# Second expert layer of the first group as three bf16 products

## What was changed

For the first group, `second` takes three bf16 products per tile in place of one fp32 product: high times high, low times high, high times low. ScalarE makes the high parts of the second weights (`split2`) and of the hidden tile (`hid_hi`); VectorE makes the low part of the weights (`split2`), GpSimd that of the hidden tile (`hid_lo`). The parts lie in the space of the first weights and in the ring of four attention tiles, which the attention therefore takes over only after the group's second layers. The other groups stay in fp32. The order of all four engines is new.

```diff
+PARTED = (0,)
+SPLIT_STEPS = [(t, e, p) for t in PARTED for e in range(E) for p in range(STEPS[t])]
...
+        def w2_part(e, k):
+            return w_in[:, 0, e, :].bitcast(BF16)[:, k * FF:(k + 1) * FF]
+        def hid_part(t, e, p, k):
+            return pT[:, SPLIT_STEPS.index((t, e, p)) % PT_RING, :].bitcast(BF16)[:, 512 * k:512 * (k + 1)]
...
+            def hid_lo(t, e, p):                                    # GpSimd
+                pool.wait_ge(s["hid_hi"], SPLIT_STEPS.index((t, e, p)) + 1)
+                pool.tensor_tensor(hid_part(t, e, p, 1), hid[:, step_of(t, e, p) % HID_RING, :], hid_part(t, e, p, 0), ALU.subtract).then_inc(s["hid_lo"], 1)
...
+            def split2(e):                                          # VectorE
+                dve.wait_ge(s["w2_hi"], e + 1)
+                dve.tensor_tensor(w2_part(e, 1), w_in[:, 1, e, :], w2_part(e, 0), ALU.subtract).then_inc(s["w2_lo"], 1)
...
-                if u == 0:
-                    dve.wait_ge(s["w1_lo"], E)
+                if u < SC_RING:
+                    dve.wait_ge(s["y_mm"], E * (PARTED[-1] + 1))
...
+            def hid_hi(t, e, p):                                    # ScalarE
+                n = SPLIT_STEPS.index((t, e, p))
+                act.wait_ge(s["relu"], step_of(t, e, p) + 1)
+                if n >= PT_RING:
+                    before = SPLIT_STEPS[n - PT_RING]
+                    act.wait_ge(s["y_mm"], before[0] * E + before[1] + 1)
+                act.activation(hid_part(t, e, p, 0), hid[:, step_of(t, e, p) % HID_RING, :], ACT.Copy).then_inc(s["hid_hi"], 1)
+            def split2(e):                                          # ScalarE
+                act.wait_ge(in_w[1][e // 2], 16)
+                act.wait_ge(s["w1_lo"], e + 1)
+                act.activation(w2_part(e, 0), w_in[:, 1, e, :], ACT.Copy).then_inc(s["w2_hi"], 1)
...
+                if t in PARTED:                                     # TensorE, second
+                    pe.wait_ge(s["w2_lo"], e + 1)
+                    pe.wait_ge(s["hid_lo"], SPLIT_STEPS.index((t, e, STEPS[t] - 1)) + 1)
                 for b in range(SIZES[t]):
                     for c in range(FC):
                         m, c0 = step_of(t, e, c // PER_BANK[t]), c % PER_BANK[t] * N[t] + b * S
+                        if t in PARTED:
+                            for q, (h, w) in enumerate(((0, 0), (1, 0), (0, 1))):
+                                last = pe.matmul(tiles_of(Y, t, e % TOGETHER[t] * N[t])[:, b, :], hid_part(t, e, c // PER_BANK[t], h)[:, c0:c0 + S],
+                                                 w2_part(e, w)[:, c * D:(c + 1) * D], start=(c == 0 and q == 0), stop=(c == FC - 1 and q == 2))
+                            continue
```

The order, in the stretch that the prediction speaks of. TensorE before and after, around the end of the group; then ScalarE after, and GpSimd after:

```diff
-first.0.7.1 gateT.1 second.0.6 logits.2 bias2.1 first.1.0.0 second.0.7 first.1.1.0 first.1.2.0 gateT.2 l1a.0 second.1.0
+second.0.4 first.1.0.0 first.1.1.0 gateT.1 second.0.5 first.1.2.0 bias2.1 logits.2 second.0.6 first.1.3.0 first.1.4.0 second.0.7 first.1.5.0 l1a.0
...
+preload_exp.1 split2.0 split.2 split.3 first.0.0.0 first.0.0.1 hid_hi.0.0.0 hid_hi.0.0.1 split2.1 first.0.1.0 first.0.1.1 split.4 split.5 gates.0
...
+hid_hi.0.6.0 split2.6 hid_hi.0.6.1 first.1.0.0 first.1.1.0 hid_hi.0.7.0 split2.7 hid_hi.0.7.1 first.1.2.0
...
+hid_lo.0.5.1 hid_lo.0.6.0 hid_lo.0.6.1 hid_lo.0.7.0 hid_lo.0.7.1 constants.4 products.0 root2.0 mask.0 mask.1 mask.2
```

More of the change, by code:

```diff
@@ L79 @@
         warm.0 warm.1 warm.2 warm.3 warm.4 warm.5 warm.6 warm.7 warm.8 warm.9 warm.10 warm.11 warm.12 warm.13 warm.14 warm.15 warm.16 warm.17 warm.18
-        warm.19 warm.20 warm.21 warm.22 warm.23 warm.24 warm.25 warm.26 warm.27 warm.29 embed warm.28 warm.31 warm.30 warm.33 warm.32 warm.35 warm.34
-        joined hyper1 style1 norm0.0 style2 adapter.0 adapter.1 adapter.2 adapter.3 warm.37 warm.36 warm.39 warm.38 first.0.0.0 first.0.0.1
-        first.0.1.0 logits.0 norm0.1 first.0.1.1 second.0.0 norm0.2 gateT.0 first.0.2.0 first.0.2.1 second.0.1 bias2.0 first.0.3.0 first.0.3.1
@@ L83 @@
[L83 to L94, removed]
-    "act": """
[L96 to L104, removed]
@@ L105 @@
-    "dve": """
[L106 to L116, removed]
@@ L117 @@
-    "pool": """
[L118 to L121, removed]
+        warm.19 warm.20 warm.21 warm.22 warm.23 warm.24 embed warm.25 warm.26 warm.27 joined hyper1 style1 warm.29 warm.28 warm.31 warm.30 norm0.0
@@ new lines @@
+        style2 warm.33 adapter.0 adapter.1 adapter.2 warm.32 warm.35 warm.34 warm.37 warm.36 warm.39 warm.38 first.0.0.0 first.0.0.1 first.0.1.0
+        first.0.1.1 adapter.3 logits.0 norm0.1 first.0.2.0 first.0.2.1 second.0.0 first.0.3.0 gateT.0 norm0.2 first.0.3.1 second.0.1 first.0.4.0
+        first.0.4.1 first.0.5.0 first.0.5.1 bias2.0 second.0.2 first.0.6.0 first.0.6.1 second.0.3 logits.1 first.0.7.0 first.0.7.1 second.0.4
+        first.1.0.0 first.1.1.0 gateT.1 second.0.5 first.1.2.0 bias2.1 logits.2 second.0.6 first.1.3.0 first.1.4.0 second.0.7 first.1.5.0 l1a.0
@@ new lines @@
+        first.1.6.0 gateT.2 second.1.0 l1b.0 l1c.0 l1d.0 second.1.1 first.1.7.0 first.2.0.0 ada second.1.2 cond_x.0 second.1.3 bias2.2 project.0.0
+        project.0.1 second.1.4 sel.0.0 second.1.5 sel.0.1 first.2.1.0 first.2.2.0 scores.0 scores.1 vee.0 second.1.6 second.1.7 first.2.3.0
+        first.2.4.0 scores.2 scores.3 l1a.1 second.2.0 second.2.1 l1b.1 scores.4 scores.5 first.2.5.0 probsT.0 l1c.1 l1d.1 second.2.2 second.2.3
+        first.2.6.0 first.2.7.0 cond_x.1 second.2.4 second.2.5 probsT.1 scores.6 scores.7 project.1.0 project.1.1 second.2.6 second.2.7 probsT.2 vee.1
@@ new lines @@
+        sel.1.0 l1a.2 sel.1.1 probsT.3 l1b.2 l1c.2 l1d.2 probsT.4 values.0 scores.8 scores.9 values.1 values.2 values.3 scores.10 cond_x.2 probsT.5
+        ctx.0 project.2.0 project.2.1 scores.11 probsT.6 sel.2.0 cxT.0 sel.2.1 probsT.7 values.4 values.5 values.6 values.7 scores.12 scores.13
+        probsT.8 probsT.9 ctx.1 scores.14 probsT.10 vee.2 cxT.1 probsT.11 scores.15 values.8 values.9 values.10 values.11 probsT.12 probsT.13 ctx.2
+        x2.0 x2.1 cxT.2 probsT.14 probsT.15 values.12 values.13 values.14 values.15 norm3.0 x2.2 norm3.1 ctx.3 ffn1.0 cxT.3 ffn1.1 x2.3 norm3.2 ffn2.0
@@ new lines @@
+        ffn1.2 norm3.3 ffn2.1 x3T.0 ffn1.3 x3T.1 down.0 ffn2.2 down.1 expert.0 ffn2.3 x3T.2 up.0 expert.1 x3T.3 down.2 up.1 expert.2 down.3 up.2
+        expert.3 up.3""",
+    "act": """
+        joined preload_ln softplus1 split.0 softplus2 preload_exp.0 split.1 preload_exp.1 split2.0 split.2 split.3 first.0.0.0 first.0.0.1
+        hid_hi.0.0.0 hid_hi.0.0.1 split2.1 first.0.1.0 first.0.1.1 split.4 split.5 gates.0 hid_hi.0.1.0 first.0.2.0 first.0.2.1 hid_hi.0.1.1 split.6
+        split2.2 split2.3 first.0.3.0 first.0.3.1 hid_hi.0.2.0 hid_hi.0.2.1 first.0.4.0 first.0.4.1 split.7 hid_hi.0.3.0 hid_hi.0.3.1 first.0.5.0
+        first.0.5.1 split2.4 hid_hi.0.4.0 hid_hi.0.4.1 first.0.6.0 first.0.6.1 hid_hi.0.5.0 split2.5 first.0.7.0 gates.1 first.0.7.1 hid_hi.0.5.1
+        hid_hi.0.6.0 split2.6 hid_hi.0.6.1 first.1.0.0 first.1.1.0 hid_hi.0.7.0 split2.7 hid_hi.0.7.1 first.1.2.0 first.1.3.0 gates.2 first.1.4.0
+        first.1.5.0 first.1.6.0 angles high_qk.0.0 high_qk.0.1 first.1.7.0 first.2.0.0 sel.0.0 sel.0.1 first.2.1.0 first.2.2.0 soft.0 first.2.3.0
+        first.2.4.0 first.2.5.0 first.2.6.0 soft.1 probsT.0 first.2.7.0 high_qk.1.0 probsT.1 high_qk.1.1 soft.2 soft.3 soft.4 probsT.2 sel.1.0
+        probsT.3 probsT.4 soft.5 soft.6 ctx.0 probsT.5 high_qk.2.0 high_qk.2.1 soft.7 probsT.6 cxT.0 sel.2.0 probsT.7 soft.8 soft.9 ctx.1 soft.10
+        probsT.8 probsT.9 soft.11 probsT.10 cxT.1 probsT.11 soft.12 soft.13 ctx.2 probsT.12 probsT.13 soft.14 soft.15 cxT.2 probsT.14 probsT.15 ctx.3
+        norm3.0 norm3.1 preload_ffn.0 ffn1.0 cxT.3 ffn1.1 norm3.2 norm3.3 ffn1.2 x3T.0 ffn1.3 x3T.1 down.0 down.1 expert.0 x3T.2 expert.1 down.2 x3T.3
+        expert.2 down.3 expert.3""",
@@ new lines @@
+    "dve": """
+        ids stats0.0 embed hyper1 norm0.0 style1 ids2.0 ids2.1 angles.0 squares stats1.0 softplus1 split.0 softplus2 slope.0 style.0 low.0 stats0.1
+        split.1 split2.0 stats0.2 split.2 split.3 norm0.1 norm0.2 adapter gates1.0 stats1.1 split2.1 gates2.0 split.4 weigh.0.0 stats1.2 slope.1
+        angles.1 slope.2 split.5 split.6 style.1 split2.2 gateT.0 weigh.0.1 split2.3 bias2.0 low.1 weigh.0.2 split.7 split2.4 weigh.0.3 gates1.1
+        gates2.1 split2.5 weigh.0.4 split2.6 style.2 gateT.1 weigh.0.5 split2.7 weigh.0.6 gates1.2 angles.2 gates2.2 weigh.0.7 low.2 products.0
+        gateT.2 angles.3 mix.0 bias2.1 selectors step.0 stats2.0 weigh.1.0 weigh.1.1 norm2.0 mask ada cond_x.0 weigh.1.2 weigh.1.3 bias2.2 low_qk.0.0
+        low_qk.0.1 ff_split.0 weigh.1.4 sel.0.0 sel.0.1 weigh.1.5 add.0 vee.0 max.0 weigh.1.6 weigh.1.7 add.1 max.1 add.2 products.1 add.3 max.2 max.3
+        mix.1 weigh.2.0 add.4 weigh.2.1 step.1 stats2.1 weigh.2.2 weigh.2.3 norm2.1 max.4 add.5 cond_x.1 max.5 weigh.2.4 weigh.2.5 add.6 max.6 add.7
```

(20 more changed lines are left out.)

## The program it belongs to

```python
hid = jax.nn.relu(jnp.einsum('nd,edf->nef', h_flat, exp_w1) + exp_b1)   # 8 experts, 128 -> 512
eout = jnp.einsum('nef,efd->ned', hid, exp_w2) + exp_b2                 # 512 -> 128
y = jnp.einsum('ned,ne->nd', eout, combine)
return x + y.reshape(x.shape)
```

## Where the time went without the edit

| what | value |
|---|---|
| median of three runs | 128.88 us |
| profiled execution: its time, its span on the slowest core | 128.57 us, 126.8 us |
| busy: TensorE, VectorE, ScalarE, GpSimd | 114.7, 94.3, 77.2, 58.8 us |
| chain that ended last: TensorE, its second expert layer alone (L1062) | 56%, 14% |
| second expert layer: 256 fp32 records, busy | 31.9 us |

### Profiler output for the unedited kernel

One profiled execution on the slowest core, in us unless ns is written; L12 is line 12 of the kernel. 1 busy time (PEld: TensorE's weight loads), 2 busy tenths in 40 slices (PEclk: granted clock), 3 DMA queues, 4 the chain that ended last, 5 costly groups with the idle time before them and its releaser, 6 DMA issues.

```text
span 126.8 us, 3376 instructions; the slowest of 8 cores (125.4 to 126.8 us)
## 1 busy us (share of the span) xinstructions
PE 114.7 (90%) x1210; PEld 102.4 (81%) x1210; DVE 94.3 (74%) x325; ACT 77.2 (61%) x195; POOL 58.8 (46%) x75
## 2 busy tenths in 40 slices
PE   5858999999979999999998999999999999999900
PEld 4647969999969999999987999997777888998600
DVE  1379899689595886965699867769999889643691
ACT  6314585843925359747699167884799989524700
POOL 8944240300000009129999979757856851100150
PEclk9997579999999999999999999999999999999995
DMA  0699999997878981000000000000000000000002
GB/s 0 186 228 261 250 248 291 235 323 197 292 225 257 291 249 59 0 5 0 0 5 0 3 5 0 0 0 5 3 3 5 0 5 0 0 0 5 0 0 83
DMA packets 10144, 11.79 MB, mean 93 GB/s; under 512 B 1344, under 2 KB 6784, under 8 KB 10000
## 3 DMA queue, kind: packets, MB, share of 16 engines
q1 hardware_dynamic: 9984, 11.55, 32.7%
q10 hardware_dynamic: 144, 0.03, 0.1%
HBM read 11.31 MB, written 0.26 MB: 91 GB/s over the span
## 4 chain that ended last, share of the span: by engine, by line
PE 56%; SPq 16%; DMA 10%; DVE 9%; issue 4%; ACT 3%; DVEq 0%
PE bank L1062 14%; DMA dt_row<-in_dt 10%; SPq L331 7%; PE bank L1162 6%; PE bank L1217 3%; PE bank L1043 3%; PE bank L1223 3%; SPq L336 3%; PE bank L1044 3%; PE bank L1047 3%; SPq L332 3%; PE bank L1176 3%; PE bank L1152 2%; PE bank L1110 2%; DVE w_in L734 2%
## 5 line engine op out<-in xcount | busy, mean ns | idle before, releaser
L848 ACT ACTIVATE hid<-bank,cols 128x128 f32<-128x128 f32 (+1 forms) x96 | 30.3, 409 | 14.4 <-PE bank L1047 14.3
L1062 PE MATMUL bank<-w_in,hid 128*128 128x128 f32 x256 | 31.9, 277 | 0.0
L1062 PEld LDWEIGHTS bank<-w_in,hid 128*128 128x128 f32 x256 | 30.1, 192 | 0.2
L375 POOL TENSOR_TENSOR rstd<-var_eps,minus_half 128x1 f32<-128x1 f32 (+1 forms) x17 | 10.4, 612 | 31.8 <-DVE var_eps L523 26.1
L1043 PE MATMUL bank<-hs_hi,w_parts 128*128 128x128 bf16 (+1 forms) x96 | 20.5, 242 | 1.2 <-DVE w_parts L637 0.9
L1044 PE MATMUL bank<-hs_hi,w_parts 128*128 128x128 bf16 (+1 forms) x96 | 20.5, 242 | 0.0
L1047 PE MATMUL bank<-hs_lo,w_parts 128*128 128x128 bf16 (+1 forms) x96 | 20.4, 241 | 0.0
L392 POOL TENSOR_TENSOR bias<-bias,mask_f 128x512 f32<-128x512 f32 x16 | 19.9, 1275 | 0.0
L418 POOL TENSOR_TENSOR w_in<-w_in,mx 128x512 f32<-128x512 f32 x16 | 16.7, 1048 | 3.1 <-DVE mx L742 2.9
L650 DVE SCALAR_TENSOR_TENSOR x<-bank,gate,x 128x128 f32<-128x128 f32 x32 | 10.5, 347 | 5.5 <-PE bank L1062 4.6
L399 POOL TENSOR_TENSOR xn<-x,mats 128x128 f32<-128x128 f32 (+1 forms) x3 | 1.7, 552 | 24.5 <-DVE x L650 22.3
(11 more groups left out here) (211 smaller groups left out, 232.2 us busy)
## 6 DMA issues: line engine op xcount, KB each, us to landing
w_in<-in_w SPq DMA_DIRECT2D x8, 512.0 KB, 10.4
mats<-in_later_mats SPq DMA_DIRECT2D x1, 1488.0 KB, 13.2
rows<-in_rows SPq DMA_DIRECT2D x1, 512.0 KB, 10.7
x<-in_x SPq DMA_DIRECT2D x2, 128.0 KB, 6.5
out<-w_parts SPq DMA_DIRECT2D x4, 64.0 KB, 1.6
mats<-in_style_mats SPq DMA_DIRECT2D x1, 224.0 KB, 5.0
mats<-in_first_mats SPq DMA_DIRECT2D x1, 164.0 KB, 4.7
expert_w<-in_expert_w SPq DMA_DIRECT2D x1, 64.0 KB, 4.6
```

The source lines that it names most:

```text
L848: last = act.activation(hid[:, m % HID_RING, at], banks[HIDDEN[m % 2]][:, at], ACT.Relu, bias=col("exp_b1", e * FC + PER_BANK[t] * p + c))
L1062: last = pe.matmul(tiles_of(Y, t, e % TOGETHER[t] * N[t])[:, b, :], hid[:, m % HID_RING, c0:c0 + S], w_in[:, 1, e, c * D:(c + 1) * D], sta ...
```

## Timing with the edit

Run time went up by 4.2%.

The changed kernel takes 134.0 us (median of four, 133.44 to 134.25) where the kernel before takes 128.83: a ratio of 1.0415, 95% interval 1.0381 to 1.0449. The forecast was 131.2 us, 127.5 to 134.5: slower, as measured, but at +2.4 us it has less than half of the +5.2 us. The profiled execution has a span of 131.7 us (126.8 before).

The account below looks back on a forecast made before the run. ScalarE was to pace the first group, ending it about 5 us later: 128.9 + 5 - 2 (first layers moved ahead) - 0.5 = 131.4 us. Predicted 131.2 us, range 127.5 to 134.5.

Parts of the forecast that it names:

- TensorE's gain: First group's second layers: three bf16 products take 1.34 us per expert in place of 1.84, removing 4.0 us over eight experts.
- ScalarE becomes the pacer: First group: each expert needs 3.9 us of ScalarE against 2.7 us of TensorE, so ScalarE sets the pace.
- GpSimd itself has room: First group: GpSimd idled 22.3 us in the kernel before, so it can take the low hidden parts.
- The end of the group at 51 to 52 us: First group's last second layer ends there with some stalls, 49.5 us at best, where 46.0 us stood.
- the sum: Whole kernel: 128.9 + 5 (later group end) - 2 (TensorE gets back) - 0.5 = 131.4 us.
- ScalarE's load and its stalls: First group: 29.6 us of ScalarE work from 17.36 us, to 47.0 us without one stall; some stalls expected.
- The 2 us that TensorE was to get back: Behind the first group: three first layers of the next group, 0.67 us each, move ahead, returning some 2 us.
- 0.5 us more: Last term of the forecast's addition, taken off as - 0.5 after the 2 us, with no separate explanation.
- the late mask: GpSimd's mask, made late, was said to work against the 2 us that TensorE gets back; no size of its own.

## Looking back

### Why the prediction was right in its direction and less than half in its size

**The main cause.** The sixteen low hidden parts on GpSimd cost 4.1 us of the 5.2 us. Without them the changed kernel takes 129.87 us; with them run but read by nobody, 134.14 us; cut to 8 of 512 columns with every wait kept, 130.05 us. They cost by blocking VectorE's operations that read and write SBUF, not by being waited for: in the changed kernel an operation on one column lasts 1.19 us instead of 0.21 while a subtraction runs, and a weight low part up to 1.65 us instead of 0.68. TensorE then waits 3.7 us for VectorE in the first group; before it waited 0.9.

Part of the 4.1 us comes through TensorE's clock, which core 1, shown above, does not tell. In the same execution cores 0, 3 and 7 wait 2.0 to 2.3 us in one piece for VectorE's copy of the gates, which on core 3 stands behind two weight low parts of 2.96 us (1.28 us on core 1). Behind that their granted clock is 0.66 to 0.72 from 35 to 40 us, a mixture of the two levels, 1.2 and 2.4 GHz, and one second layer takes 2.6 to 2.7 us. Core 3, timeline:

```profile
34.52 1.21 PE L1067 MATMUL bank<-mats,gateT 128*128 128x128 f32 x4 [2.25 <-DVE gateT L638]
35.52 2.69 PE L1110 MATMUL bank<-w_in,pT 128*128 128x128 bf16 x24
39.35 1.50 PE L1110 MATMUL bank<-w_in,pT 128*128 128x128 bf16 x24
```

The three cores that kept a granted clock of 1.00 from 20 to 45 us have spans of 129.7 to 130.2 us, the others 130.8 to 131.7. With the low parts left out all eight cores kept it, with 126.7 to 127.9 us. By these spans some 2.3 us of the price are the blocking itself, and on the slowest cores up to 1.5 us more go with a lower clock; that is an estimate, as no run held the clock apart. Core 1's own low stretch lay earlier (0.50 and 0.92 from 15 to 25 us), and core 7 of the kernel before has the same one, so that one does not need the subtractions.

**TensorE's gain: right.** Predicted 1.34 us for one second layer in bf16 where fp32 took 1.84; the trace after shows 1.34. That is 4.0 us over eight experts.

**"ScalarE becomes the pacer": wrong for this kernel, right as a bound under it.** Cutting ScalarE's sixteen conversions to 8 columns, 5.9 us less work, gained 1.0 us only (133.01 us). ScalarE stood idle for 1.8 us at a stretch in the changed kernel, waiting for a second layer. Only with the subtractions gone or narrow is ScalarE busy in all 25 us from 20 to 45 us. That is where TensorE's 4.0 us went: the new order with fp32 products takes 130.18 us, and the same order with bf16 products and all of ScalarE's and VectorE's added work, but without the subtractions, takes 129.87. The 0.3 us between them lie within the spread of the runs, so nothing measurable was left of the 4.0 us. That it was ScalarE's conversions and not VectorE's low parts that took them is read from ScalarE's full 25 us; no run took the conversions alone out of that kernel.

**"GpSimd itself has room": the step that failed.** It was read from the 22.3 us that GpSimd idled, and the subtractions were priced only as a step of 1.0 to 1.3 us ahead of the last second layer, at nothing for VectorE. Idle time of its own GpSimd had; but VectorE worked in that stretch for some 4 us in every 5, and its operations within SBUF stood still while a subtraction ran. That cost 4.1 us. A subtraction took 1.36 us on average, 1.15 at the least and 1.68 at the most, as it is held up in its turn.

**The end of the group at 51 to 52 us: right, by luck.** The last second layer ended at 51.8 us, 5.8 us late, where about 5 us stood in the sum. ScalarE's load and its stalls were to explain it; what held TensorE back was VectorE, blocked by GpSimd: without the subtractions the group ended at 48.0 us.

**The 2 us that TensorE was to get back, and 0.5 us more: mis-sized.** From the group's end to the span's end the delay shrank from 5.8 to 4.9 us, so 0.9 us came back where 2 stood. The 0.5 us stood in the sum with the wrong sign: the text called the late mask a cost and subtracted it. In the sum's own terms these are the misses: 0.8 us on the delay, 1.1 us on what comes back, 0.5 us that should not have been taken off, together 2.4 of the 2.6 us between the sum, 131.4 us, and 134.0. The chain that ended last, after, shows two places behind the group where time is lost (start us, us):

```profile
65.14 1.67 DVE ff_tanh L795
...
78.58 2.13 DVE f L714
```

They lasted 0.69 and 0.34 us in the kernel before, where no mask addition ran beside them. The mask is made at 60.53 us now (38.07 before, between the fifth and sixth experts of the first group), so GpSimd's mask additions run later, from 61.09 to 72.85 and from 75.63 to 80.61 us; and the new order moves the first of the two operations from 35.09 to 65.14 us. So both now stand beside mask additions. The same two operations last 1.65 and 2.13 us with the new order alone, which costs 1.4 us. Whether these two make up that 1.4 us was not tried; the order alone also starts the first second layer 1.9 us later and ends the last one 2.4 us later than before. A lower clock does not show there: its profiled core was granted 0.74 and 0.58 in the two stretches from 10 to 20 us, that of the kernel before 0.59 and 0.73, and 1.00 from 20 to 45 us in both.

**The differences measured:** 128.8 + 1.4 (order) - 0.3 (bf16 products less their conversions, within the spread) + 4.1 (the subtractions) = 134.0 us. They are differences of one row of runs, so they add up by construction.

### What to carry to other kernels

GpSimd's idle time in a profile is no free time for large operations from SBUF while VectorE works from SBUF beside it: look which VectorE operations there read two SBUF operands or run SBUF to SBUF, and price the move by their stretched durations. Before trading fp32 products for bf16 ones, add up the conversions on the engine that makes them: here nothing measurable was left of TensorE's 4.0 us. To tell a blocking cost from a waiting cost, run the suspected work with nobody reading it, and then a narrow version with every wait kept. And look at all cores: the one whose profile is shown here did not have the loss of clock that three others had behind the same blocking.

### What the runs showed of the hardware that was not expected

- Blocking does not depend on the size of the VectorE operation: operations on 128x1 elements waited 1.0 us, nearly as long as a whole GpSimd subtraction of 128x512 (1.15 us). Operations that read PSUM beside a running subtraction kept their times (the gated sum L675, 0.6 us for two at 40.01 us, with three subtractions from 38.08 to 42.22 us).
- A VectorE operation that waits is not always served between two GpSimd operations: the 128x128 maximum at 78.58 us lasted 2.13 us, to the end of the last of four mask additions of 1.25 us each, though one of them ended 0.8 us after it began.
- Sixteen subtractions whose result nobody used made the kernel before 10 us slower (138.78 us), part of it through TensorE's clock: after a wait of 2.68 us matmuls of 256 columns followed each other every 0.21 us, where they had taken 0.11, and a second layer took 3.75 us instead of 1.95; the granted clock was 0.68 and 0.63 in the two stretches of 5 us around it, mixtures of the levels of 1.2 and 2.4 GHz.
